# A ViT block on one core: the third rounded parts copied from SBUF, waits for low parts split, scale products one step later, row loads one step earlier

## The chip, the cores and the metric

The kernel runs on one core of one Trainium2 chip. The metric is the device time of one execution in microseconds (us). Before the change the median of three runs is 933.1 us.

## The reference, cut to what matters

64 images of 3x128x128 become 4,096 tokens of 192 numbers by 16x16 patches. They pass 12-head attention, a gated attention unit (GAU), a shared feed-forward network and 8 experts of which each token takes two.

```python
t = conv(x, conv_w) + conv_b                          # 64 images x 64 tokens x 192
q, k, v = (t @ w.T + b for w, b in qkv)               # 12 heads of 16
h = softmax(q @ k.T * scale) @ v @ wo.T + bo
s = layernorm(h)
xn = layernorm(s) * ln_gamma + ln_beta
u, v, base = split(silu(xn @ uv_W + uv_b))
q, k = rope(base * gamma_qk + beta_qk)
h = h + s + (u * (relu(q @ k.T / L + bias)**2 @ v)) @ o_W + o_b
x = layernorm(h)
moe = sum over the two best experts of gate * (relu(x @ W1[e] + b1[e]) @ W2[e] + b2[e])
out = h + moe + 0.2 * (relu(x @ sW1.T + sb1) @ sW2.T + sb2)
```

## The kernel before, in words

The five engines run their own instruction streams, written out by hand. Semaphores order them: `then_inc` on the producer, `wait_ge` (or `least`, which leaves out a wait for zero) on the consumer. A wait at the head of an engine's stream holds up everything behind it.

**Split numbers.** Many products are made from rounded numbers. `Packed` holds four tiles of an operand of 192 rows: `hi` (first 128 rows, rounded), `lo` (what the rounding left), `both` (rows 128 to 191 rounded on 64 partitions, their low part on the other 64) and `rest` (rows 128 to 191 rounded once more, with bias rows). `product` (line 139) issues five matmuls over them. For tokens (`tok`) and normalised rows (`xn_t`) ScalarE (ACT) writes `hi`, `both` and `rest` from PSUM in `conv_out` and `xn_t_out`, and VectorE (DVE) writes the low parts in `tok_lo_out` and `xn_lo_out`.

**The first part** goes over 8 groups of 512 tokens (G = 8). `both(g)` is the body of a loop of 6 steps on each engine. It holds the attention of group g, the convolution and qkv products of group g + 1 and the GAU of group b = g - 1, interleaved. `front(0)` is its first, shorter form, and `last(7)` its last, in which the shared network of the first token halves is mixed in. In `both`, `gqk(b)` (scale products q k of the GAU, four matmuls) stands before `turn_att(g, 1)` (two transposes of an attention result) on TensorE (PE).

**The shared network** goes over 16 halves of 256 tokens (`hs`, `ys` on PE; `x_hi_out`, `hs_hi_out` on ACT; `x_lo_out`, `hs_lo_out`, `ys_out` on DVE). `x_lo_out` waits for all three parts of `x_hi_out`. During it GpSimd (POOL) sends the tokens' rows to the regions of their experts in memory (`send`, line 738), with the gates from `gates(batch)` on DVE, and loads the expert weights (`load_w2`).

**The experts** go over 39 slots of 256 or 128 rows (`slots`). SyncE (SP) loads each slot's rows (`load`, lines 564 and 566), PE turns them (`turn_x`, lines 1635 and 1636), ACT and DVE split them and the weights (`weights_and_x`), and PE makes `h` and `y`. The first two loads stand in SP's stream behind the loop over the halves. In that loop the last step issues `load_h2(15)`, which waits until `store(13)` has landed (`out_stored`).

```python
        for h in range(HALVES):
            ...
                load_h2(h)
                if h < HALVES - 1:
                    store(h - 1)
```

Of the kernel before, what the change touches and what calls it, by code (L numbers as in the profile page):

```python
# [16 lines left out]
F32 = mybir.dt.float32  # L17
# [4 lines left out]
ACT = mybir.ActivationFunctionType  # L22
# [142 lines left out]
def tower(nc, d, scope, psum):  # L165
# [318 lines left out]
    def _(sp):  # L484
# [99 lines left out]
        for h in range(HALVES):  # L584
            if h + 2 < HALVES:
                sp.wait_ge(x_hi, 3 * h + 3)
                sp.wait_ge(x_lo, 2 * h + 2)
                load_x3(h + 2)
            if h == 0:
                sp.wait_ge(proj_done, SUB * G)  # L590
                load_w1(0)
            else:
                load_h2(h)
                if h < HALVES - 1:
                    store(h - 1)
            if h in W1_LOADS:
                load_w1(1 + W1_LOADS.index(h))
        for (a, b), part in zip(PARTS, sent):
            for k in range(TOPK):
                sp.wait_ge(part[k], 16 * (b - a))  # L600
        sp.wait_ge(table_ready, 1)
        load(0, 0)
        load(1, 1)
        store(HALVES - 2)
# [21 lines left out]
    def _(pool):  # L626
# [161 lines left out]
        pool.wait_ge(shared_lo, 2)  # L788
        load_w2(range(4, NE - 1))
        pool.wait_ge(x_lo, 2 * (HALVES - 1))  # L790
        load_w2(range(NE - 1, NE))
# [43 lines left out]
    def _(act):  # L835
# [8 lines left out]
        def conv_out(g, j):  # L844
            if j == 0:
                act.wait_ge(conv_done, g + 1)
            else:
                act.wait_ge(chunk_done, KP * g + KP)
            least(act, v_done, 2 * g)
            for part in ([tok.hi[:]] if j == 0 else [tok.both[0:TAIL], tok.rest[0:TAIL]]):  # L850
                n = part.shape[0]
                act.activation(part, psum[0:n, j, :], ACT.Identity, bias=b_conv[0:n, j:j + 1]).then_inc(tok_hi, 1)

# [50 lines left out]
        def xn_t_out(g, j):  # L904
            act.wait_ge(xn_turned, 2 * g + j + 1)
            least(act, uv_done, 9 * g)
            for part in ([xn_t.hi[:]] if j == 0 else [xn_t.both[0:TAIL], xn_t.rest[0:TAIL]]):
                act.activation(part, psum[0:part.shape[0], 6 + j, :], ACT.Copy).then_inc(xn_hi, 1)

# [300 lines left out]
    def _(pe):  # L1210
# [205 lines left out]
        def both(g):  # L1416
# [3 lines left out]
            scores(g, 3)  # L1420
            proj(g, 0)
            gqk(b)
            turn_att(g, 1)
            uv(b, 6)
# [273 lines left out]
    def _(dve):  # L1698
# [27 lines left out]
        def tok_lo_out(g, j):  # L1726

            dve.wait_ge(tok_hi, 3 * g + (3 if j else 1))
            least(dve, v_done, 2 * g)
            hi, lo = (tok.both[0:TAIL], tok.both[TAIL:P]) if j else (tok.hi[:], tok.lo[:])  # L1730
            n = hi.shape[0]
            dve.scalar_tensor_tensor(lo, psum[0:n, j, :], b_conv[0:n, j:j + 1], hi.bitcast(F32), ALU.add, ALU.subtract).then_inc(tok_lo, 1)

        def xn_lo_out(g, j):

            dve.wait_ge(xn_hi, 3 * g + (3 if j else 1))
            least(dve, uv_done, 9 * g)
# [305 lines left out]
        def x_lo_out(h):  # L2043
            dve.wait_ge(x_hi, 3 * h + 3)
            least(dve, hs_done, HP * h)
            dve.tensor_tensor(xs_t.lo[:], x3_in[h % 2][:, 0, :], xs_t.hi[:].bitcast(F32), ALU.subtract).then_inc(x_lo, 1)
            dve.tensor_tensor(xs_t.both[TAIL:P], x3_in[h % 2][0:TAIL, 1, :], xs_t.both[0:TAIL].bitcast(F32), ALU.subtract).then_inc(x_lo, 1)  # L2047

# [73 lines left out]
        def last(g):  # L2122
# [41 lines left out]
            x_lo_out(2)  # L2164
            silu(g, 0)
            ys_out(1, (0,))
            silu(g, 1)
# [6 lines left out]
            silu(g, 4)  # L2174
            gates(0)
            logits_out(b)
# [232 lines left out]
```

## Time and profile before

| what | value |
|---|---|
| runs | 932.67, 933.1, 935.12 us; median 933.1 |
| profiled execution, its own time | 932.99 us |
| its span | 931.2 us |
| TensorE (PE) busy | 858.9 us, 92% |
| weight loads of TensorE (PEld) busy | 790.0 us, 85% |
| VectorE (DVE) busy | 583.5 us, 63% |
| ScalarE (ACT) busy | 454.0 us, 49% |
| GpSimd (POOL) busy | 316.8 us, 34% |
| mean granted clock of TensorE | 0.983 |

The span runs from the first to the last instruction, so 1.8 us of the time lie around it. TensorE is busy in nearly all of it, so what a wait costs is read from the gaps in its row of instructions. An idle time in brackets stands at the instruction that ended it, with the engine that released it. A granted clock of 1.00 is 2.4 GHz and 0.50 is 1.2 GHz.

### The profile page before, as it was taken

To read this page: it belongs to the slowest core of one execution; us is meant where nothing else is said; L and a number is where in the kernel's file an instruction comes from. 1 tells how busy PE (TensorE), PEld (TensorE's weight loads), DVE (VectorE), ACT (ScalarE), POOL (GpSimd) and SP (SyncE) were. 2 spreads that over 40 slices of the span, in tenths; PEclk is the share of its full clock that TensorE was granted. 3 is DMA by queue.
4 is the path that set the end of the run, shared out by engine and by line. 5 is a ranking of instruction groups with operands and counts; after the bars stand their busy time and mean duration, and the time that the engine had idled before them with its cause. 6 is when DMAs were issued, how large, how long until landed. Compare 5 with 4: busy or idle time off the path is not lost. (4 is left out here: it accounts for less than half of the span.)

```text
span 931.2 us, 18516 instructions
## 1 busy us (share of the span) xinstructions
PE 858.9 (92%) x5700; PEld 790.0 (85%) x5701; DVE 583.5 (63%) x1190; ACT 454.0 (49%) x922; POOL 316.8 (34%) x420
## 2 busy tenths in 40 slices
PE   5888999999989999999899999989999999999994
PEld 3667888888878787887889999879999999999994
DVE  3667868577685776867876578854444444444441
ACT  4445455354554536445544334345555555555551
POOL 3012022130211303113066377603444544444442
PEclk9999999999999999999999999999999999999997
DMA  7610033060320604822332489742333333333221
GB/s 253 199 69 1 1 124 133 0 255 0 153 102 0 255 0 175 305 99 88 105 108 84 145 280 305 251 163 52 46 49 51 50 49 50 51 51 52 38 38 18
DMA packets 53200, 98.85 MB, mean 106 GB/s; under 512 B 10163, under 2 KB 43541, under 8 KB 50197
## 3 DMA queue, kind: packets, MB, share of 16 engines
q1 hardware_dynamic: 36916, 77.87, 25.5%
q0 software_dynamic: 14448, 18.06, 10.5%
q10 hardware_dynamic: 1792, 2.36, 0.7%
q8 instruction: 24, 0.39, 0.2%
q14 instruction: 20, 0.16, 0.1%
HBM read 72.36 MB, written 48.40 MB: 130 GB/s over the span
## 5 line engine op out<-in xcount | busy, mean ns | idle before, releaser
L1676 PE MATMUL psum<-w_sb,h_t 128*128 x852 | 144.8, 326 | 0.0
L815 POOL DMA_INDIRECT out<-y_slot,tokens x71 | 111.3, 1568 | 95.0 <-ACT y_slot L1177 62.7
L1676 PEld LDWEIGHTS psum<-w_sb,h_t 128*128 128x128 f32 x852 | 137.5, 190 | 0.0
L657 POOL TENSOR_TENSOR coef<-coef,minus_half 128x4 f32<-128x4 f32 x8 | 8.2, 1021 | 246.6 <-DVE coef L1793 246.6
L139 PE MATMUL psum<-xs_t_hi,ws_hi 128*128 128x256 f32 (+1 forms) x291 | 83.7, 287 | 3.4 <-DVE xs_t_both L2047 2.1
L139 PE MATMUL psum<-xs_t_rest,ws_rest 97*128 97x256 f32 (+1 forms) x291 | 82.8, 284 | 0.0
L139 PE MATMUL psum<-xs_t_both,ws_both 128*128 128x256 f32 (+1 forms) x291 | 82.5, 284 | 0.0
L139 PE MATMUL psum<-xs_t_lo,ws_hi 128*128 128x256 f32 (+1 forms) x291 | 82.4, 283 | 0.0
L139 PE MATMUL psum<-xs_t_hi,ws_lo 128*128 128x256 f32 (+1 forms) x291 | 81.9, 282 | 0.0
L2261 DVE TENSOR_SCALAR h_t<-psum 128x512 f32<-128x512 f32 (+1 forms) x39 | 25.1, 644 | 76.6 <-PE psum L139 76.6
L738 POOL DMA_INDIRECT slot_rows<-w_sb,rows x64 | 65.9, 1030 | 19.6 <-issue 17.8
L1184 ACT ACTIVATE ws_hi<-w 128x768 fp32r x39 | 32.9, 844 | 76.6 <-PE psum L139 76.6
L1053 ACT ACTIVATE hs_hi<-psum 128x512 fp32r<-128x512 f32 x48 | 28.3, 597 | 71.0 <-PE psum L139 69.8
L809 POOL CAST tokens<-meta 128x1 uint32 (+1 forms) x71 | 36.9, 520 | 75.5 <-DMA out<-y_slot,tokens 46.6
L139 PEld LDWEIGHTS psum<-xs_t_hi,ws_hi 128*128 128x128 f32 x291 | 56.2, 193 | 4.6 <-issue 2.8
L1177 ACT ACTIVATE y_slot<-y_slot,meta 128x192 f32<-128x192 f32 x71 | 32.3, 455 | 53.5 <-DVE y_slot L2270 49.8
L877 ACT ACTIVATE probs<-probs 128x768 f32<-128x768 f32 x32 | 26.9, 841 | 63.2 <-DVE probs L1758 63.0
L1506 PE MATMUL psum<-ws_both,hs_hi 128*128 128x384 f32 x160 | 52.6, 383 | 4.7 <-DVE hs_lo L2054 4.6
L139 PEld LDWEIGHTS psum<-xs_t_hi,ws_lo 128*128 128x128 f32 x291 | 56.1, 193 | 0.0
L139 PEld LDWEIGHTS psum<-xs_t_rest,ws_rest 97*128 97x128 f32 x291 | 56.1, 193 | 0.0
L139 PEld LDWEIGHTS psum<-xs_t_both,ws_both 128*128 128x128 f32 x291 | 55.9, 192 | 0.0
L139 PEld LDWEIGHTS psum<-xs_t_lo,ws_hi 128*128 128x128 f32 x291 | 55.7, 192 | 0.0
(299 smaller groups left out, 2435.8 us busy)
## 6 DMA issues: line engine op xcount, KB each, us to landing
slot_rows<-pad_rows SPq DMA_DIRECT2D x8, 3104.0 KB, 14.3
w_sb<-patches SPq DMA_DIRECT2D x7, 1536.0 KB, 6.6
w<-w SPq DMA_DIRECT2D x8, 1152.0 KB, 8.8
x_slot<-slot_rows SPq DMA_DIRECT2D x32, 194.0 KB, 2.5
w_sb<-w POOLq DMA_DIRECT2D x8, 576.0 KB, 7.1
out_rows<-h_of_groups SPq DMA_DIRECT2D x16, 192.0 KB, 2.8
out<-out_rows SPq DMA_DIRECT2D x16, 192.0 KB, 3.4
h_of_groups<-h SPq DMA_DIRECT2D x6, 384.0 KB, 2.5
```

Of the source, the lines that this page charges most:

```text
L139: m = pe.matmul(out, stationary[i], moving[i], start=(i == 0), stop=(i == 4))
L657: step(pool.tensor_tensor(coef[:, 1, :], coef[:, 0, :], minus_half[:], ALU.pow))
L738: pool.indirect_dma_start(out=d["slot_rows"], out_offset=bass.IndirectOffsetOnAxis(ap=rows[:, k, t:t + 1], axis=0), in_=x3_all[:, t, :], i ...
L809: pool.tensor_copy(tokens[:, at:at + 1], meta[:, bass.ds(s, 1), j, 1]).then_inc(tokens_ready, 1)
L815: pool.indirect_dma_start(out=d["out"], out_offset=bass.IndirectOffsetOnAxis(ap=tokens[:, at:at + 1], axis=0), in_=y_slot[:, at, 1, :], in ...
L877: act.activation(x, x, ACT.Exp).then_inc(exp_done, 1)
L1053: act.activation(flat(hs_hi)[:, SLOT * 2 * b:SLOT * 2 * (b + 1)], psum[:, hs_bank(n), :], ACT.Relu).then_inc(hs_hi_ready, 1)
L1177: act.activation(y_slot[:, at, 1, :], y_slot[:, at, 0, :], ACT.Copy, scale=meta[:, bass.ds(s, 1), j, 0]).then_inc(y_ready, 1)
L1184: act.activation(ws1.hi[:], w1[:, bass.ds(e, 1), 0].rearrange("p a n -> p (a n)"), ACT.Copy).then_inc(w1_by_act, 1)
L1506: pe.matmul(*first, start=(c == 0), stop=False)
L1676: m = pe.matmul(psum[:, row_tiles(s)[j], 0:EMB], h_t[par][:, c, P * j:P * j + P], w2[:, bass.ds(e, 1), c, :].rearrange("p a n -> p (a n)") ...
L2261: dve.tensor_scalar(h_t[par][:, 2:4, 0:P * tiles(s)], h_chunks(1, s), 0.0, None, ALU.max).then_inc(h_by_dve, 1)
```

## The change

1. In `conv_out` and `xn_t_out` the `rest` tile is copied from the rounded `both` tile in SBUF and not from PSUM; ACT waits for its own `both` before it. The values are the same. DVE's low part of `both` waits for the second part (3g + 2) where it waited for the third (3g + 3).
2. `x_lo_out` waits for the first part for `lo` and for the second part for `both`, where it waited for all three. SP waits for all three already, and POOL gets such a wait of its own before the last `load_w2`.
3. In `both` on PE, `turn_att(g, 1)` stands before `gqk(b)`.
4. In `last` on DVE, `gates(0)` stands seven steps earlier, behind `silu(g, 0)`.
5. On SP, the waits for the sent rows and `load(0, 0)`, `load(1, 1)` stand before `load_h2(15)` and not behind it.

```diff
@@ SP
+            if h == HALVES - 1:
+                for (a, b), part in zip(PARTS, sent):
+                    for k in range(TOPK):
+                        sp.wait_ge(part[k], 16 * (b - a))
+                sp.wait_ge(table_ready, 1)
+                load(0, 0)
+                load(1, 1)
             if h == 0:
...
             if h in W1_LOADS:
                 load_w1(1 + W1_LOADS.index(h))
-        for (a, b), part in zip(PARTS, sent):
-            for k in range(TOPK):
-                sp.wait_ge(part[k], 16 * (b - a))
-        sp.wait_ge(table_ready, 1)
-        load(0, 0)
-        load(1, 1)
         store(HALVES - 2)
@@ POOL
         load_w2(range(4, NE - 1))
+        pool.wait_ge(x_hi, 3 * (HALVES - 1))
         pool.wait_ge(x_lo, 2 * (HALVES - 1))
@@ ACT, conv_out (xn_t_out has the same with ACT.Copy and xn_hi)
-            for part in ([tok.hi[:]] if j == 0 else [tok.both[0:TAIL], tok.rest[0:TAIL]]):
-                n = part.shape[0]
-                act.activation(part, psum[0:n, j, :], ACT.Identity, bias=b_conv[0:n, j:j + 1]).then_inc(tok_hi, 1)
+            part = tok.both[0:TAIL] if j else tok.hi[:]
+            n = part.shape[0]
+            act.activation(part, psum[0:n, j, :], ACT.Identity, bias=b_conv[0:n, j:j + 1]).then_inc(tok_hi, 1)
+            if j == 1:
+                act.wait_ge(tok_hi, 3 * g + 2)
+                act.activation(tok.rest[0:TAIL], tok.both[0:TAIL].bitcast(F32), ACT.Copy).then_inc(tok_hi, 1)
@@ PE, both
             proj(g, 0)
+            turn_att(g, 1)
             gqk(b)
-            turn_att(g, 1)
             uv(b, 6)
@@ DVE, tok_lo_out (xn_lo_out the same with xn_hi)
-            dve.wait_ge(tok_hi, 3 * g + (3 if j else 1))
+            dve.wait_ge(tok_hi, 3 * g + 1 + j)
@@ DVE, x_lo_out
-            dve.wait_ge(x_hi, 3 * h + 3)
+            dve.wait_ge(x_hi, 3 * h + 1)
             least(dve, hs_done, HP * h)
             dve.tensor_tensor(xs_t.lo[:], x3_in[h % 2][:, 0, :], xs_t.hi[:].bitcast(F32), ALU.subtract).then_inc(x_lo, 1)
+            dve.wait_ge(x_hi, 3 * h + 2)
@@ DVE, last
             silu(g, 0)
+            gates(0)
             ys_out(1, (0,))
...
             silu(g, 4)
-            gates(0)
             logits_out(b)
```

On SP, at the end of the halves, before the change (`out_rows<-h_of_groups` is `load_h2`, `out<-out_rows` is `store`, `x_slot<-slot_rows` is `load`):

```order
L544 DMA out_rows<-h_of_groups 128x384 [waits out_stored,h2_kept]
L548 DMA out<-out_rows 128x2x192 [waits shared_ready]
L544 DMA out_rows<-h_of_groups 128x384 [waits out_stored,h2_kept]
L564 TENSOR_LOAD slot_row [waits sent2_0,sent1_1,sent2_1,sent1_0,table_ready,sent0_1,sent0_0]
L564 ISA x2
L566 ISA
L566 DMA x_slot<-slot_rows 128x2x194
```

And after it, at the same place:

```order
L548 DMA out<-out_rows 128x2x192 [waits shared_ready]
L564 TENSOR_LOAD slot_row [waits sent2_0,sent1_1,sent2_1,sent1_0,table_ready,sent0_1,sent0_0]
L564 ISA x2
L566 ISA
L566 DMA x_slot<-slot_rows 128x2x194
L564 TENSOR_LOAD slot_row
L564 ISA x2
L566 ISA
L566 DMA x_slot<-slot_rows 128x2x194
L544 DMA out_rows<-h_of_groups 128x384 [waits out_stored,h2_kept]
```

The first two row loads have passed `load_h2(15)` and its wait for `store(13)`; they stand right behind the issue of `store(13)`.

On ACT, in the loop body, where `conv_out(g + 1, 1)` and `xn_t_out(g, ...)` stand, before:

```order
L852 ACTIVATE tok_both<-psum,b_conv_sb 64x512 [waits v_done,chunk_done]
L852 ACTIVATE tok_rest<-psum,b_conv_sb 64x512
L905 ISA
L88 REGISTER_ALU [waits xn_turned]
L908 ACTIVATE xn_t_hi<-psum 128x512 [waits uv_done]
L905 REGISTER_ALU
L908 ACTIVATE xn_t_both<-psum 64x512 [waits uv_done,xn_turned]
L908 ACTIVATE xn_t_rest<-psum 64x512
```

And after:

```order
L854 ACTIVATE tok_both<-psum,b_conv_sb 64x512 [waits v_done,chunk_done]
L856 ISA
L857 ACTIVATE tok_rest<-tok_both 64x512 [waits tok_hi]
L910 ISA
L88 REGISTER_ALU [waits xn_turned]
L913 ACTIVATE xn_t_hi<-psum 128x512 [waits uv_done]
L910 REGISTER_ALU
L913 ACTIVATE xn_t_both<-psum 64x512 [waits uv_done,xn_turned]
L915 ISA
L916 ACTIVATE xn_t_rest<-xn_t_both 64x512 [waits xn_hi]
```

Both `rest` copies keep their place, read the `both` tile, and wait for it.

On PE, in the loop body behind `proj(g, 0)`, before (the matmuls on `qk_t` are `gqk`, those on `att` are `turn_att`):

```order
L1212 MATMUL psum<-w_o_sb,att_t 128x192 [waits att_t_ready]
L1212 MATMUL psum<-w_o_sb,att_t 128x192
L1329 REGISTER_ALU [waits rope_ready]
L1212 MATMUL psum<-qk_t 128x128 [waits silu_ready]
L1212 MATMUL psum<-qk_t 128x128 x3
L1285 REGISTER_ALU
L1290 MATMUL psum<-consts_sb,att 96x128 [waits h1_ready,att_ready]
L1290 MATMUL psum<-consts_sb,att 96x128
```

And after:

```order
L1220 MATMUL psum<-w_o_sb,att_t 128x192 [waits att_t_ready]
L1220 MATMUL psum<-w_o_sb,att_t 128x192
L1293 REGISTER_ALU
L1298 MATMUL psum<-consts_sb,att 96x128 [waits h1_ready,att_ready]
L1298 MATMUL psum<-consts_sb,att 96x128
L1337 REGISTER_ALU [waits rope_ready]
L1220 MATMUL psum<-qk_t 128x128 [waits silu_ready]
L1220 MATMUL psum<-qk_t 128x128 x3
```

The two transposes have passed the four scale products and their waits.

## Rows read from the trace of the kernel before

**Rows 1.** Busy time in three stretches (us, engines, granted clock, DMA share).
```profile
375.50:393.00 17.50, 16.19 (x110) 14.64 (x109) 16.90 (x29) 8.00 (x18) 1.81 (x1) 1.00 0.85 295
...
616.50:619.90 3.40, 3.38 (x14) 3.33 (x15) 1.21 (x4) 1.64 (x4) 0.37 (x2) 0.52 0.15 43
700.00:800.00 100.00, 100.00 (x737) 100.00 (x736) 46.76 (x88) 55.00 (x115) 49.09 (x64) 1.00 0.33 48
```

**Rows 2.** Timeline of PE in one step of the loop (start, duration, operation, idle before).
```profile
385.25 1.16 PE L1212 MATMUL psum<-qk_t 128*128 128x128 f32 x8 [0.95 <-DVE v_nat L1810]
386.24 0.38 PE L1290 MATMUL psum<-consts_sb,att 128*96 128x128 f32 x2
...
393.26 0.49 PE L1212 MATMUL psum<-patch_hi,w_conv_hi 128*128 128x512 f32 x1 [0.35 <-DVE probs_t L1764]
...
409.65 0.47 PE L139 MATMUL psum<-tok_hi,w_qkv_hi 128*128 128x512 f32 x1 [0.36 <-DVE tok_both L1732]
...
418.65 0.47 PE L139 MATMUL psum<-xn_t_hi,w_uv_hi 128*128 128x512 f32 x1 [0.25 <-DVE h L1846]
```

**Rows 3.** Timeline of DVE in the same step.
```profile
405.50 0.38 DVE L1791 BATCH_NORM_AGGREGATE mean_var<-stats 128x2 f32<-128x6 f32 x4 [0.16 <-DVE stats L1785]
...
408.67 0.74 DVE L1732 SCALAR_TENSOR_TENSOR tok_both<-psum,b_conv_sb,tok_both 64x512 fp32r<-64x512 f32 x1 [0.32 <-ACT tok_rest L852]
...
414.34 0.68 DVE L1739 TENSOR_TENSOR xn_t_both<-psum,xn_t_both 64x512 fp32r<-64x512 f32 x1 [0.18 <-ACT xn_t_rest L908]
```

**Rows 4.** Timeline of ACT in the same step.
```profile
407.38 0.68 ACT L852 ACTIVATE tok_both<-psum,b_conv_sb 64x512 fp32r<-64x512 f32 x1
...
414.20 1.25 ACT L858 ACTIVATE q_a<-psum,head_mask_sb 128x512 f32<-128x512 f32 x2
...
420.09 0.60 ACT L916 ACTIVATE tanh<-psum 128x512 f32<-128x512 f32 x1
422.32 1.86 ACT L930 ACTIVATE x<-h,coef 128x192 f32<-128x192 f32 x4 [1.64 <-POOL coef L687]
```

**Rows 5.** Groups of ACT by form over the whole span (busy, mean ns of one).
```profile
L842 ACT ACTIVATE patch_hi<-w_sb 128x512 fp32r<-128x512 f32 x48 | 29.0, 626 | 26.1 <-PE psum L1212 23.9 <-DMA w_sb<-patches 2.1
...
L908 ACT ACTIVATE xn_t_rest<-psum 64x512 fp32r<-64x512 f32 x8 | 4.7, 586 | 0.0
```

**Rows 6.** Timeline of DVE in the first two groups.
```profile
25.31 0.25 DVE L1707 TENSOR_SCALAR rope_tab<-rope_sb,qk_gain_sb 128x64 f32<-128x64 f32 x1 [4.13 <-DMA b_gau_sb<-b_gau]
...
68.92 1.25 DVE L1799 TENSOR_SCALAR xn<-h,mean_var,coef 128x192 f32<-128x192 f32 x4 [2.20 <-POOL coef L665]
```

**Rows 7.** Timeline of DVE in the shared network, half 13.
```profile
590.10 0.43 DVE L2046 TENSOR_TENSOR xs_t_lo<-x_in,xs_t_hi 128x256 fp32r<-128x256 f32 x1 [0.22 <-ACT xs_t_rest L1045]
```

**Rows 8.** Timeline of POOL behind its first twelve sends.
```profile
524.26 1.75 POOL L683 TENSOR_TENSOR coef<-coef,minus_half 128x4 f32<-128x4 f32 x1 [11.96 <-DVE coef L1859]
```

**Rows 9.** Timeline of SP at the end of the halves.
```profile
603.79 0.39 SPq L548 DMA_DIRECT2D out<-out_rows  x1
612.35 0.33 SPq L544 DMA_DIRECT2D out_rows<-h_of_groups  x1
613.93 1.61 SPq L566 DMA_DIRECT2D x_slot<-slot_rows  x2
```

**Rows 10.** Timelines of PE, ACT and DVE at the first slot.
```profile
616.52 0.45 PE L1635 MATMUL psum<-consts_sb,x_slot 128*128 128x128 f32 x1 [3.56 <-DMA x_slot<-slot_rows]
...
621.87 0.39 PE L139 MATMUL psum<-xs_t_hi,ws_hi 128*128 128x256 f32 x1 [0.29 <-DVE hs_lo L2054]
...
613.88 0.84 ACT L1184 ACTIVATE ws_hi<-w 128x768 fp32r x1 [5.76 <-PE psum L139]
617.65 0.38 ACT L1186 ACTIVATE xs_t_hi<-psum 128x256 fp32r<-128x256 f32 x1 [2.93 <-PE psum L1636]
...
614.85 0.96 DVE L2279 TENSOR_TENSOR ws_lo<-w,ws_hi 128x768 fp32r<-128x768 f32 x1 [0.17 <-ACT ws_hi L1184]
618.59 0.42 DVE L2281 TENSOR_TENSOR xs_t_lo<-psum,xs_t_hi 128x256 fp32r<-128x256 f32 x1 [2.78 <-ACT xs_t_rest L1188]
```

More of the change, by code:

```diff
@@ L906, in xn_t_out @@
             least(act, uv_done, 9 * g)
-            for part in ([xn_t.hi[:]] if j == 0 else [xn_t.both[0:TAIL], xn_t.rest[0:TAIL]]):
-                act.activation(part, psum[0:part.shape[0], 6 + j, :], ACT.Copy).then_inc(xn_hi, 1)
+            part = xn_t.both[0:TAIL] if j else xn_t.hi[:]
+            act.activation(part, psum[0:part.shape[0], 6 + j, :], ACT.Copy).then_inc(xn_hi, 1)
+            if j == 1:
+                act.wait_ge(xn_hi, 3 * g + 2)
+                act.activation(xn_t.rest[0:TAIL], xn_t.both[0:TAIL].bitcast(F32), ACT.Copy).then_inc(xn_hi, 1)
         def tanh_of(g, k):
@@ L1734, in xn_lo_out @@
         def xn_lo_out(g, j):
-            dve.wait_ge(xn_hi, 3 * g + (3 if j else 1))
+            dve.wait_ge(xn_hi, 3 * g + 1 + j)
             least(dve, uv_done, 9 * g)
```

## The prediction

> **What bounds the kernel now.** I first read the busy time by stretches. In the expert slots TensorE (PE) is busy for 100 of 100 us at the full clock of 2.4 GHz [rows 1]: whatever is saved ahead of them comes off the end, and nothing inside them is touched. Ahead of them PE is mostly busy too, so I went through its timeline for the waits that stand in the six steps of the loop, and looked up on the releasing engine what was late. In a step (57.4 us long, and the six are alike) PE waits 0.36 us for the low part of the tokens (`tok_both` by DVE), 0.25 us for `h`, 0.95 us ahead of the scale products and 0.35 us for `probs_t` [rows 2]. The largest single wait in the places that the change touches is 3.56 us at the first slot, for the first row load [rows 10]. SP's timeline says why that load is late: `store(13)` is issued at 603.79, the next instruction, `load_h2(15)`, only at 612.35, since it waits for that store to land, and the row loads stand behind it, from 613.93 on [rows 9].
>
> **Third parts and finer waits in the loop.** ACT's work stays one copy for one copy. What moves is when DVE may make the low part of `both`. For tokens DVE sat idle for 0.32 us until ACT's `rest` was done, so it had finished `tok_lo` at 408.67 - 0.32 = 408.35 [rows 3]. ACT's `both` ends at 407.38 + 0.68 = 408.06 [rows 4], before that. So DVE starts at 408.35, 0.32 earlier, and ends at 409.09. The `rest` copy now starts when ACT has seen its own `both` finish. No row shows ACT waiting for itself; DVE does so in 0.16 [rows 3], and I take that. The copy out of SBUF costs 0.63, as the rounded patch copies [rows 5]. It ends at 408.06 + 0.16 + 0.63 = 408.85, still ahead of DVE's 409.09, so DVE releases PE, 0.32 us earlier, and of PE's 0.36 us 0.04 is left.
>
> For the normalised rows DVE waits 0.18 for `rest` [rows 3]; that goes. Behind `xn_t_both` on DVE stand the copies of q and k without a wait, and then `h`, for which PE waits 0.25 at 418.65 [rows 2]. PE now comes there 0.32 earlier, DVE 0.32 + 0.18 = 0.50 earlier. The matmul starts 0.50 earlier, with 0.07 of wait left. Both waits stand in all six steps: 6 x 0.50 = 3.0 us. What is behind `h` moves with it: its moments, POOL's coefficients, and ACT's `x` at 422.32, for which ACT waits 1.64 us [rows 4].
>
> ACT pays for this. Copies on ACT overlapped by 0.1; with a wait between them the `q_a` row at 414.20 comes 0.1 + 0.16 + 0.04 = 0.30 later, less the 0.32 by which all is earlier. The 0.04 is 626 less 586 ns, SBUF against PSUM as source [rows 5]. So ACT's copies and the `tanh` at 420.09 stay where they are, and the 1.64 us of idle time behind it [rows 4] covers that. If DVE's work behind the `tanh` were what the next exponentials wait for, the cover would be gone and the step would gain between 0 and 0.32. I take 0.50, since the row behind the `tanh` waits for POOL. Bounds for the six steps: 0 and 6 x (0.36 + 0.25) = 3.7 us.
>
> The Trainium skill (VectorE: DVE Perf Modes, Specifications) says that ScalarE sits closer to PSUM, which speaks against a copy out of SBUF. The trace agrees for the normalised rows, by the 0.04 us above. By the rule alone the change would lengthen ACT's work and gain nothing; by the row that price is hidden.
>
> In the first two groups the same waits go, but other things end last: DVE waits 4.13 us for the last weights from memory, and then 2.20 us for POOL's coefficients [rows 6]. I count nothing there; at most 0.4 us each.
>
> **Scale products one step later.** The two transposes take a place in the 0.95 us in which PE waits for `v_nat` ahead of the scale products [rows 2]. Behind the products they took some 0.14 us of issue (386.24 to the next matmul). But from 375.5 to 393.0 DVE is busy for 16.90 of 17.50 us [rows 1], without a wait, and PE waits for it again at 393.26, 0.35 us for `probs_t` [rows 2]. What PE saves at 386 it waits there. Value 0; bounds 0 and 6 x 0.14 = 0.8 us gained. If the attention result came late the scale products would wait behind the transposes; 0.95 us covers that.
>
> **Gates seven steps earlier.** POOL starts its sends some 3 us earlier, but behind the first twelve it waits 11.96 us for DVE's moments [rows 8]. The three small DVE instructions go into an idle time. Value 0.
>
> **Waits of the shared network.** DVE waits 0.22 us for `xs_t_rest` ahead of `xs_t_lo` [rows 7], a dozen times in all. PE does not wait for these parts but for `hs_lo`, which DVE makes after ACT's own copy. Only where DVE is behind does the 0.22 reach PE; half 13 is such a place, with two long DVE instructions ahead of `hs_lo`. Bounds 0 and 0.22; I take 0.1. POOL's new wait ends long before its last weight load matters.
>
> **Row loads.** They pass one load (two queue instructions, each with its register load) and its wait. By then the table is ready and the sends have landed, since POOL has gone on to its weight loads. So the first load is issued at 603.79 + 0.39 + about 1.3 (613.93 was 1.58 behind 612.35, with 0.33 for that issue [rows 9]) = 605.5, 8.4 us earlier. But its queue holds `store(13)`, which took until 612.35 to land beside POOL's weight loads. Early bound: it has landed when PE arrives at 616.52 - 3.56 = 612.96. Late bound: it starts only when that store has landed and takes what it took before, 616.52 - 613.93 = 2.59: 614.94. I take the middle, 613.9, as the weight loads run out at that time.
>
> What follows has another gate. ACT's `ws_hi` ends at 613.88 + 0.84 = 614.72, and before that ACT cannot split the rows; now it does so at 617.65, 1.13 after PE's first transpose, most of it at half clock [rows 10]. With the load at 613.9 the split starts at 614.7 to 615.0. DVE's `xs_t_lo` comes 0.94 behind it and not before `ws_lo` ends (614.85 + 0.96 = 615.81), so at 615.9 where it was 618.59 [rows 10]: 2.7 us. All DVE work behind it is unbroken, down to the `hs_lo` that releases PE at 621.87 [rows 10]. Value 2.7; bounds 614.94 + 1.13 = 616.07, hence 617.65 - 616.07 = 1.6, and 618.59 - 615.83 = 2.8. What stands behind: `load_h2(15)` now waits behind the row loads, but its rows are wanted only some ten us later.
>
> The Trainium skill (DMA: Bandwidth & Descriptors, Queues, rings and completion order) says that a DMA engine takes turns between the queues with work, a packet at a time. By it the row loads would move beside the weight loads, and the early bound, 2.8, holds. The store that took 8 us for 192 KB speaks for a queue that gets less than its turn.
>
> **Sum.** 3.0 + 0.1 + 2.7 = 5.8 us. The profiled execution took 932.99 us (span 931.2), 0.1 under the median of the runs, 933.1. So 932.99 - 5.8 = 927.2 us.
>
> **Rivals.**
> A. The clock. Behind the wait of 3.56 us the granted clock was 0.52 in 616.5 to 619.9 [rows 1], beside work that DVE held up anyway. The waits that are left at the first slot (PE stands until the load lands and again until `hs_lo`) may be followed by such a stretch in the first `h` products, where PE is what is late. 3.4 us at half clock cost up to 1.7 us: 928.9. For it: the wait is broken up, not gone. Against: less than half is left. The other way, low stretches that now stand elsewhere may go: down to 925.
>
> B. The row loads bring little, because their queue is starved longer than the late bound: 3.1 us gained, 929.9. For it: the 8.2 us of `store(13)`. Against: the weight loads run out.
>
> C. The loop gains nothing, because ACT or DVE, not `h`, sets the next step: 2.8 gained, 930.2. For it: ACT's 0.30. Against: its 1.64 us idle.
>
> D. The transposes count after all: 0.8 more, 926.4.
>
> E. The other side: ACT's wait for itself costs much more than DVE's 0.16. Its place is ahead of both `rest` copies; the price falls on `q_a`, `tanh` and the exponentials. It is covered until it eats the 1.64 us of idle time and the 0.32: about 2 us. To turn the 2.8 us gained elsewhere into 2.8 lost it must go 0.93 us beyond, 2.9 us in all; at 3.1 us the time is 932.99 - 2.8 + 6 x (3.1 - 1.96) = 937.0. No row shows such a wait.
>
> F. Nothing moves, 933: the gains of the loop and of the load are both taken up by waits behind them.
>
> **From this to the numbers.** Forecast 0.58, A's loss 0.13, B 0.09, C 0.09, D and a cleaner clock 0.05, E 0.03, F 0.03. A measurement of this kernel tells about 0.3%, 2.8 us, from no change: 930.3. Faster: 0.58 + 0.13 + 0.05 and two thirds of B and C, 0.88; with the chance that two of the losses meet, 0.83. Same 0.13, slower 0.04. The range takes in A, B and most of C above, and D with 1.7 us of clock below: 924.7 to 930.2.
>
> **What would show it.** Right: a loop step of 56.9 us for 57.4; no wait on `tok_both` above 0.1 us and about 0.07 on `h`; `probs_t` 0.5 for 0.35; ACT's `rest` copies some 0.16 behind the end of `both`; row load issued at about 8 us ahead of before, and a wait under 1.5 us in place of 3.56; first `h` product pair 2.7 us nearer to the end of the last `hs`. Wrong: a `rest` copy that ends after DVE's low part, a new wait behind `tanh`, a row load that lands after 615 on the old scale, or a half clock under the first `h`.

## The result and the profile after

The changed kernel takes 927.7 us (median, 926.24 to 928.78), the kernel before 934.76 us beside it on the same chip: a ratio of 0.9921, 95% interval 0.9899 to 0.9942, faster by 5.4 to 9.4 us. The forecast was 927.2. The profiled execution took 928.43 us with a span of 926.6, against 932.99 and 931.2 before: 4.6 us less.

Where the 4.6 us come from is read best by cutting both traces at the same instructions of TensorE (PE). The stretches are: one loop step; A, from the first GAU product of the last group (`uv(7, 0)`) to the first output product of half 13 (`ys(13)`), which is called the cut here; B, from the cut to the last `hs` product of the shared network; the wait for the first rows; slot 0. At the cut PE waits for DVE's low part of that half. First the changed kernel. The columns are busy time by engine (PE, its weight loads, DVE, ACT, POOL), granted clock, DMA share, GB/s.

```profile
139.17:196.03 56.86, 54.25 (x332) 46.53 (x332) 41.84 (x83) 28.91 (x58) 11.36 (x15) 1.00 0.28 102
...
476.42:595.98 119.56, 114.93 (x802) 110.32 (x802) 88.25 (x221) 50.34 (x108) 78.34 (x87) 0.97 0.66 209
595.98:609.32 13.34, 13.04 (x96) 12.40 (x96) 6.98 (x14) 3.67 (x8) 6.59 (x10) 1.00 0.73 249
609.32:611.77 2.45, 0.01 (x1) 0.03 (x1) 1.10 (x2) 0.84 (x1) 0.00 (x0) 1.00 1.04 404
611.77:619.70 7.93, 7.62 (x46) 7.41 (x47) 5.22 (x11) 3.71 (x8) 0.62 (x2) 0.78 0.40 130
```

The same five stretches of the kernel before:

```profile
137.24:194.66 57.42, 54.04 (x333) 46.67 (x333) 42.02 (x83) 28.78 (x58) 11.33 (x15) 1.00 0.27 103
477.20:597.71 120.51, 114.80 (x802) 110.23 (x802) 88.34 (x221) 50.62 (x109) 80.00 (x88) 0.97 0.65 208
597.71:612.96 15.25, 14.65 (x96) 13.98 (x96) 7.08 (x14) 3.33 (x7) 5.62 (x9) 0.89 0.79 278
612.96:616.52 3.56, 0.00 (x1) 0.03 (x1) 1.52 (x2) 0.84 (x1) 0.00 (x0) 0.98 0.53 131
616.52:624.38 7.86, 7.57 (x47) 7.29 (x48) 4.80 (x10) 3.71 (x8) 0.37 (x2) 0.79 0.24 67
```

PE at the cut, before and after:

```profile
597.71 0.41 PE L1506 MATMUL psum<-ws_both,hs_hi 128*128 128x384 f32 x1 [1.65 <-DVE hs_lo L2054]
...
595.98 0.41 PE L1514 MATMUL psum<-ws_both,hs_hi 128*128 128x384 f32 x1 [1.32 <-DVE hs_lo L2063]
```

A step is 0.54 us shorter (five steps: 2.69), A 0.95, B 1.91, the wait 1.11; slot 0 is 0.07 longer and what follows 0.08. The start, up to the first of these steps, is 1.93 us later, although that stretch gained a shorter token wait as well. 2.69 + 0.95 + 1.91 + 1.11 - 0.07 - 0.08 - 1.93 = 4.58. Two terms of that stood in no sum. One is the 1.93 of the start. The other is most of the 1.91: the same 96 matmuls keep PE busy for 14.65 us before, at a granted clock of 0.89, and for 13.04 at 1.00. So 1.6 us are clock, and the other 0.3 us are less idle time.

In the loop no wait is printed at the token rows nor at `h`, where PE stood 0.36 and 0.25 us [rows 2] (the view prints idle times above 0.15 us); the turned attention is ahead of the scale products, and `probs_t` is still waited for:

```profile
384.58 0.40 PE L1298 MATMUL psum<-consts_sb,att 128*96 128x128 f32 x2 [0.51 <-ACT h L900]
385.02 1.16 PE L1220 MATMUL psum<-qk_t 128*128 128x128 f32 x8
...
392.90 0.49 PE L1220 MATMUL psum<-patch_hi,w_conv_hi 128*128 128x512 f32 x1 [0.35 <-DVE probs_t L1772]
409.04 0.47 PE L139 MATMUL psum<-tok_hi,w_qkv_hi 128*128 128x512 f32 x1
417.90 0.47 PE L139 MATMUL psum<-xn_t_hi,w_uv_hi 128*128 128x512 f32 x1
```

ACT and DVE behind that, in the same step. ACT's third copy now starts 0.71 us behind the start of the second; before, 0.59 (407.97 against 407.38 [rows 4]). DVE's low part waits for nobody:

```profile
407.03 0.68 ACT L854 ACTIVATE tok_both<-psum,b_conv_sb 64x512 fp32r<-64x512 f32 x1
407.74 0.63 ACT L857 ACTIVATE tok_rest<-tok_both 64x512 fp32r<-64x512 f32 x1
413.79 1.24 ACT L863 ACTIVATE q_a<-psum,head_mask_sb 128x512 f32<-128x512 f32 x2
```
```profile
407.24 0.75 DVE L1740 SCALAR_TENSOR_TENSOR tok_lo<-psum,b_conv_sb,tok_hi 128x512 fp32r<-128x512 f32 x1 [1.51 <-ACT tok_hi L854]
408.03 0.74 DVE L1740 SCALAR_TENSOR_TENSOR tok_both<-psum,b_conv_sb,tok_both 64x512 fp32r<-64x512 f32 x1
```

At the first slot, SP's queue, and POOL beside it. The row load goes out at 603.67, ten us earlier than in [rows 9], 0.87 us behind the moment when POOL sees its last send landed (602.80). POOL then issues four weight loads, and the rows come only at 611.7:

```profile
600.48 0.40 SPq L548 DMA_DIRECT2D out<-out_rows  x1
603.67 1.60 SPq L566 DMA_DIRECT2D x_slot<-slot_rows  x2
605.67 0.35 SPq L544 DMA_DIRECT2D out_rows<-h_of_groups  x1
```
```profile
600.21 1.16 POOL L730 DMA_DIRECT2D w_sb<-w  x2
602.80 2.12 POOL L730 DMA_DIRECT2D w_sb<-w  x4 [1.44 <-DMA slot_rows<-w_sb,rows]
611.80 0.43 POOL L799 COPY meta<-x_slot 128x4 f32<-128x4 f32 x1 [6.88 <-DMA x_slot<-slot_rows]
```

### The profile page after: what moved, and what is told of

It is laid out like the page before. It is cut to its first block and busy times, and to the rows that moved or that the text cites. A ratio compares the mean times of both kernels' runs of the same rounds, so it can differ in the third digit from the quotient of the medians.

```text
span 926.6 us, 18529 instructions
## 1 busy us (share of the span) xinstructions
PE 858.7 (93%) x5700; PEld 787.6 (85%) x5701; DVE 581.8 (63%) x1190; ACT 455.4 (49%) x922; POOL 316.5 (34%) x420
```

## The experiments

Experiments 1 to 4 ran on one chip, 5 to 8 on a second and 9 to 12 on a third, each time with the kernel before beside them. All times are medians; "ratio" is against the kernel before. The profile figures of all of them are in one table behind the last experiment.

**1. The row loads alone.** The kernel before, with

```diff
+            if h == HALVES - 1:
+                for (a, b), part in zip(PARTS, sent):
+                    for k in range(TOPK):
+                        sp.wait_ge(part[k], 16 * (b - a))
+                sp.wait_ge(table_ready, 1)
+                load(0, 0)
+                load(1, 1)
```

and the same lines gone behind the loop.

> The kernel before with one edit: SyncE issues the row loads of slots 0 and 1 ahead of the store of half 13 and of the x load of half 15. Nothing is left out. Theory (landing held by the GpSimd queue): the loads are issued as soon as the last send has landed, near 604 us of the trace, but GpSimd's four loads of second-layer weights are on the DMA engines at that time, and the rows land 7 to 9 us after issue, near 612 to 613. TensorE's wait at the first slot falls from 3.56 us only to about 2.3 to 2.7, and the kernel gains 1.0 to 1.3 us. Rival (the forecast's term): the store was what held the loads, the wait falls under 1.5 us, and the gain is 2.7. Second rival: nothing but the clock changed hands at the first slot, the wait stays at 3.3 us or more, and the gain is under 0.4.

933.2 against 934.99 us, ratio 0.9972 (0.9945 to 0.9999). The wait is 2.26 us, as the first theory had it. Slot 0 takes 7.07 us instead of 7.86 as well: PE's clock did not fall there. And B, which the edit doesn't touch, was 13.63 for 15.25: this is clock alone, and PE's idle time in it is 0.60 us as before.

```profile
601.82:615.45 13.63, 13.03 (x96) 12.36 (x96) 7.07 (x14) 3.35 (x7) 6.58 (x10) 1.00 0.72 253
```

The gain of 1.8 us by the medians lies between the 1.0 to 1.3 of the first theory and the 2.7 of the rival, and the interval takes in both.

**2. The copies and their waits alone.**

```diff
-            for part in ([tok.hi[:]] if j == 0 else [tok.both[0:TAIL], tok.rest[0:TAIL]]):
+            part = tok.both[0:TAIL] if j else tok.hi[:]
...
+                act.wait_ge(tok_hi, 3 * g + 2)
+                act.activation(tok.rest[0:TAIL], tok.both[0:TAIL].bitcast(F32), ACT.Copy).then_inc(tok_hi, 1)
...
-            dve.wait_ge(tok_hi, 3 * g + (3 if j else 1))
+            dve.wait_ge(tok_hi, 3 * g + 1 + j)
```

and the same for the unit-length rows.

> The kernel before with the third rounded parts of the tokens and of the unit-length input copied from memory instead of PSUM, and VectorE waiting for two of ScalarE's three copies instead of all three. Nothing is left out. Theory from the trace of the changed kernel: a loop step falls from 57.4 to about 57.0, 0.39 us in each of six steps (0.25 at the token rows, 0.14 at the unit-length rows), total 2.3 to 2.4 us; ScalarE waits only 0.03 us for its own copy. Rival (the forecast's term): 0.50 in each step, total 3.0. Second rival: what is gained at the tokens comes back as a later q_a copy, total under 1 us.

932.52 us, ratio 0.9955 (0.9932 to 0.9978). A step is 56.98 us for 57.40: 0.42. The 0.03 us that I had read as ScalarE's wait for itself was the wrong reading (experiment 6).

**3. The turned attention alone.**

```diff
+            turn_att(g, 1)
             gqk(b)
-            turn_att(g, 1)
```

> The kernel before with turn_att(g, 1) ahead of gqk(b), and nothing else. Nothing is left out. Theory from the trace of the changed kernel: VectorE's copy of the turned probabilities, which waited 0.13 us for TensorE though the grouped view showed it unwaited, comes 0.13 us sooner, the convolution behind it too, and a step is 0.13 us shorter: 0.8 us over six steps. Rival (the forecast's term): nothing, since TensorE waits 0.35 us for those copies either way: a step of 57.4 us as before. Second rival: uv(b, 6) or gqk's reader comes later and a step is 0.1 us or more longer.

934.25 us, ratio 0.9984 (0.9958 to 1.001): too small for the runs to tell. The trace shows it: a step is 57.27, 0.13 shorter. Before, `v_nat` and `probs_t` on DVE start 0.60 us apart:

```profile
388.34 0.56 DVE L1810 SCALAR_TENSOR_TENSOR v_nat<-tanh,psum 128x384 f32<-128x384 f32 x1
388.94 0.56 DVE L1764 COPY probs_t<-psum 128x384 f32<-128x384 f32 x1
```

With this one edit they start 0.47 apart, as in the changed kernel:

```profile
389.41 0.55 DVE L1810 SCALAR_TENSOR_TENSOR v_nat<-tanh,psum 128x384 f32<-128x384 f32 x1
389.88 0.55 DVE L1764 COPY probs_t<-psum 128x384 f32<-128x384 f32 x1
```

So `probs_t` had waited 0.13 us for PE's transposes. The idle column doesn't show it. Without the wait the second row starts 0.08 us before the first one's printed end (0.47 apart, 0.55 long), and the wait leaves 0.04 us of idle time (0.60 apart, 0.56 long), which is too short to be printed.

**4. The finer waits of the shared network alone,** with POOL's new wait.

```diff
-            dve.wait_ge(x_hi, 3 * h + 3)
+            dve.wait_ge(x_hi, 3 * h + 1)
             dve.tensor_tensor(xs_t.lo[:], ...).then_inc(x_lo, 1)
+            dve.wait_ge(x_hi, 3 * h + 2)
```

> The kernel before with VectorE's low parts of the shared expert's x waiting for one and two of ScalarE's three copies instead of all three, and GpSimd's last weight load waiting for the copies as well. Nothing is left out. Theory from the trace of the changed kernel: the stretch from the first half of the shared expert behind the loop (477 us) to the end of the last half (612.96) is 0.5 to 0.9 us shorter, about 0.1 us for each half whose x is turned in a stretch where TensorE waits. Rival (the forecast's term): 0.1 us in all, no milestone of TensorE moves by more than 0.2. Second rival: the stretch is unchanged and what the changed kernel gained there came from the earlier gates or from the clock.

934.21 us, ratio 0.9979 (0.9954 to 1.0004). The shared network ends 2.58 us sooner, counted from the start of A: 0.67 in A and 1.91 in B, B as in the changed kernel. Then the rows aren't there, and the wait at the first slot grows from 3.56 to 4.51:

```profile
478.46:598.30 119.84, 114.88 (x801) 110.27 (x802) 89.72 (x221) 50.30 (x108) 77.69 (x87) 0.97 0.67 207
598.30:611.64 13.34, 13.05 (x96) 12.39 (x96) 6.98 (x14) 3.67 (x8) 6.59 (x10) 1.00 0.75 262
611.64:616.15 4.51, 0.00 (x2) 0.03 (x1) 1.52 (x2) 0.84 (x1) 0.00 (x0) 0.72 0.93 346
```

**5. The gates alone.** `gates(0)` seven steps earlier, nothing else.

> The kernel before with gates(0) earlier on VectorE, and nothing else. Nothing is left out. Theory (the forecast's term): GpSimd's long wait near 524 us takes it up, 12 us become 16, and no milestone of TensorE moves: 477 to 598 us takes 120.5 as before, total within 0.3 us. Rival: it is behind the 0.28 us by which the changed kernel is faster in that stretch than the kernel with finer waits alone (120.2 then). Second rival: it delays VectorE's work for the shared expert, 120.7 or more.

933.98 us, ratio 1.0001 (0.9973 to 1.0028). Nothing at the end. A was 121.52 us, 1.0 longer than before and by the letter what the second rival said (120.7 or more). Of that, 0.74 are a longer wait at the cut, 2.39 us. Experiment 6, which doesn't have the edit but ran on the same chip, had 2.11 there; the four others without finer waits, on other chips, had 1.64 to 1.68. So I don't put it down to the gates, but no run shows what it was.

**6. The copies from memory without the shorter waits.** The ACT half of experiment 2 alone.

> The kernel before with the third rounded parts copied from memory instead of PSUM, but VectorE still waiting for all three copies. Nothing is left out. Theory: the source of the copy is worth nothing by itself, what pays is VectorE's shorter wait; ScalarE waits 0.03 us for its own copy and reads 0.63 instead of 0.586 us, so the step is 57.4 to 57.55, the total 0 to 0.8 us slower. Rival (the contention of ScalarE and VectorE on the same PSUM bank is what costs): the step falls by 0.1 or more. Second rival: ScalarE's wait for itself costs 0.16 a time, the step is 57.6 or more.

937.21 us, ratio 1.0023 (1.0004 to 1.0043): slower. A step is 57.70, 0.30 longer, as the second rival had it. ACT's third copy starts 0.72 us behind the second instead of 0.59, so its wait for itself is worth 0.13 us, and DVE, which here still waits for it, waits 0.41 instead of 0.32 for the tokens [rows 3] and 0.36 instead of 0.18 for the unit-length rows:

```profile
410.98 0.74 DVE L1738 SCALAR_TENSOR_TENSOR tok_both<-psum,b_conv_sb,tok_both 64x512 fp32r<-64x512 f32 x1 [0.41 <-ACT tok_rest L855]
...
416.87 0.68 DVE L1745 TENSOR_TENSOR xn_t_both<-psum,xn_t_both 64x512 fp32r<-64x512 f32 x1 [0.36 <-ACT xn_t_rest L914]
```

The copy from memory costs, and only the wait that it allows to drop pays. The other half, finer waits over copies out of PSUM, wasn't tried: nothing would then order ScalarE's and VectorE's reads of the same PSUM tile.

**7. The weight loads out of the way.** The changed kernel, with

```diff
         pool.wait_ge(shared_lo, 2)
+        pool.wait_ge(x_slot_in[0], 16)
         load_w2(range(4, NE - 1))
```

> The changed kernel, with GpSimd's loads of the second-layer weights of experts 4 to 6 waiting until the rows of slot 0 have landed. Nothing is left out. Theory (the rows are slow because those weight loads share the DMA engines with them): the loads are still issued near 604 us, held there by the last send, but land 2 to 3 us later, near 606, before the last matmul of the shared expert (609.32 in the changed kernel); TensorE's wait of 2.45 us at the first slot is gone or under 0.5, and the kernel is 2.0 to 4.0 us faster than the changed one, that is 924 to 926. Rival: the rows take 8 us whatever is beside them (the scattered rows themselves), then the wait stays at 2.0 to 2.5 us and the time is that of the changed kernel. Second rival: the weights come late instead, TensorE waits at a second layer of a slot, and the gain is lost.

927.76 us, ratio 0.9916 (0.9887 to 0.9944): no faster than the changed kernel. But the place did what the theory said. The row load is issued at 603.63, as in the changed kernel, and has landed 3.6 us later, by the profile's time from issue to landing, instead of 8.0. POOL goes on at 608.18:

```profile
608.18 2.12 POOL L730 DMA_DIRECT2D w_sb<-w  x4 [6.92 <-DMA x_slot<-slot_rows]
```

PE has no wait for rows at all, and slot 0 begins 2.71 us sooner. It takes 9.92 us instead of 7.93, though. PE now waits for DVE, which is still busy with its output additions, and the half clock lies over the matmuls behind:

```profile
612.15 0.38 PE L1655 MATMUL psum<-xs_t_hi,ws_lo 128*128 128x256 f32 x1 [0.38 <-DVE ws_lo L2289]
...
614.97 0.39 PE L139 MATMUL psum<-xs_t_hi,ws_hi 128*128 128x256 f32 x1 [0.88 <-DVE hs_lo L2064]
```
```profile
609.06:618.98 9.92, 8.47 (x48) 7.52 (x47) 6.09 (x12) 4.42 (x9) 1.93 (x5) 0.83 0.80 279
614.90:618.90 4.00, 3.93 (x20) 3.93 (x21) 1.91 (x4) 0.00 (x0) 0.00 (x0) 0.57 0.62 200
```

The Trainium skill (DMA: Bandwidth & Descriptors, Queues, rings and completion order) says that a DMA engine takes turns between queues, a packet at a time. These runs agree in kind, from issue to landing: beside the four weight loads the rows take 8.0 us and still arrive, without them 3.6, and 2.5 in the kernel before, where they went out 11.3 us behind the first of the four. Two more kernels lie between: 6.7 us where they went out 4.2 us behind it (experiment 4), 5.1 where it was 6.1 (experiment 8).

**8. Everything but the row loads.** The changed kernel with the loads where they were.

> The changed kernel with the row loads put back behind the store of half 13, everything else kept. Nothing is left out. Theory: SyncE issues them about 8 us later than the changed kernel does, near 612, and they land 2 to 3 us later since the weights are through by then; the wait at the first slot is 4.5 to 5.5 us (the shared expert ends earlier and the rows don't), the time 1.1 to 2.2 us above the changed kernel's. Rival (the forecast's term): 2.7 above it. Second rival: nothing, the wait is 2.5.

930.51 us, ratio 0.9943 (0.9921 to 0.9965). The changed kernel did not run on this chip; its ratios elsewhere were 0.9921 and 0.9917, so the loads are worth 2.1 to 2.4 us, and the intervals overlap. In the profile the wait is 4.25 us and slot 0 takes 8.28, together 2.15 us more than in the first profile of the changed kernel and 3.90 more than in the second (experiment 12).

**9. Loads and finer waits together,** on the kernel before.

> The kernel before with the two edits that meet at the end of the shared expert: the finer waits of the x low parts and the earlier row loads. Nothing is left out. Theory (the two need each other): the finer waits cut TensorE's wait behind the last x turn from 1.65 to 1.3 us and the stretch behind it runs at the full clock, so that the shared expert ends 2.6 us sooner, and the loads let the first slot follow; from 477.20 us (or its like) to the first slot's first matmul 135.3 us against 139.3 before and 137.7 with finer waits alone, 3.9 us gained, more than the 1.6 and 2.9 of either alone but less than their sum. Rival: the gains add up to 4.5 or more. Second rival: the loads alone carry it, 136.4, and the finer waits add nothing.

931.4 us, ratio 0.9964 (0.9941 to 0.9986). From the start of A to the first slot 134.87 us, 4.45 less than before; my theory gave 3.9. The two alone gave 1.63 and 2.88, in sum 4.51, which looks as if they add. But 1.6 us of clock in B are in both of these, and only once in the 4.45. Without them the two alone gave 0.0 and 1.3, and together 2.8: the earlier loads let through what the finer waits had gained. So the two need each other, as the theory said; its number was too small. By the medians it is 1.8 and 0.8 us alone and 3.3 together, which these runs can't tell from a sum.

**10. DVE's bias addition later,** on the changed kernel.

```diff
-                if h == HALVES - 4:
+                if h == HALVES - 3:
                     shared_bias_to_experts()
```

> The changed kernel, with VectorE's bias addition of 1.75 us for the experts one half later (behind the low parts of half 14 instead of ahead of those of half 13). Nothing is left out. Theory: TensorE's wait of 1.32 us near 596 is VectorE being behind with its own queue, of which this addition is the longest piece; the wait goes and the shared expert ends 1.3 us sooner, but the rows of slot 0 land no sooner, so that the wait at the first slot grows from 2.45 to about 3.7 us and the time is within 0.3 us of the changed kernel's. Rival: the gain of 1.3 arrives at the end. Second rival: the wait near 596 stays and something else than VectorE's queue sets it.

928.51 us, ratio 0.9932 (0.9908 to 0.9957), against 927.14 for the changed kernel beside it. PE's wait of 1.3 us at the cut is gone; what is left of it are 0.29 us a few matmuls on and 0.55 one half on, where the addition now is. A and B together are 2.35 us shorter, 1.7 of them because one of A's two stretches at half clock is missing in this profile. The gain turns up as a longer wait at the first slot, 4.26 us for 2.45:

```profile
597.24 0.44 PE L1514 MATMUL psum<-ws_both,hs_hi 128*128 128x384 f32 x1 [0.29 <-DVE hs_lo L2063]
603.93 0.41 PE L1514 MATMUL psum<-ws_both,hs_hi 128*128 128x384 f32 x1 [0.55 <-DVE hs_lo L2063]
613.95 0.45 PE L1643 MATMUL psum<-consts_sb,x_slot 128*128 128x128 f32 x1 [4.26 <-DMA x_slot<-slot_rows]
```

**11. Bias later, weights late, and the last low parts first.** The edits of 7 and 10, and in DVE's program

```diff
-        ys_out(HALVES - 2)
         hs_lo_out(HALVES - 1)
+        ys_out(HALVES - 2)
```

> The changed kernel with three edits more: the bias addition one half later, GpSimd's weight loads of experts 4 to 6 behind the rows of slot 0, and VectorE's low parts of the last half ahead of its output additions of the half before. Nothing is left out. Theory: the shared expert ends near 608.0 instead of 609.3, the rows land at about the same time, the last half's low parts come 1.3 us sooner so that TensorE does not wait 0.88 us for them, and slot 1 starts 2.5 to 4 us sooner than in the changed kernel: 924 to 925.5 us. Rival: as with the late weights alone, a stretch at half clock that lay over the first slot's wait moves onto its matmuls and only 0.7 to 1 us arrives: 926.5 to 927.5. Second rival: the output additions behind the low parts hold TensorE or the stores, and the time is that of the changed kernel or worse.

924.48 us (921.54 to 925.8), ratio 0.9882 (0.9851 to 0.9913), beside 927.14 (925.24 to 928.5) for the changed kernel: 2.7 us faster, and the fastest version here. The intervals of the two ratios overlap; the medians and the trace speak for it. Two of the three edits together, or the last one alone, were not run, so that all three are needed is not shown. PE doesn't wait at the cut nor for rows, A and B together are 131.86 us for 132.90, and slot 0 is at full clock:

```profile
476.77:608.63 131.86, 127.89 (x898) 122.77 (x899) 95.39 (x234) 54.02 (x115) 82.23 (x93) 0.97 0.67 209
608.63:615.89 7.26, 6.70 (x48) 5.95 (x47) 5.42 (x12) 4.43 (x9) 3.06 (x6) 1.00 0.84 313
```

**12. The changed kernel again.**

> The changed kernel itself, unedited, beside the others on one chip. What it tells: how far one kernel's profile differs from run to run. Theory: from 139 us on, every milestone of TensorE lies within 0.3 us of the first profile once the start is taken out (steps 56.86, the stretch behind 596 us 13.34, the wait at the first slot 2.4), while the start (to 139 us) differs by 1 us or more, since the first wait for the turned keys and the first stretches at half clock differ even between kernels with the same start. Rival: the start is the same as in the first profile, and the 1.9 us by which it was later than before belong to the change. Median 927.7 within 0.7.

927.14 us, ratio 0.9917 (0.9888 to 0.9947). The steps (56.85) and the two stretches of the shared network come out within 0.03 us of the first profile. The start is 1.35 us shorter, and the first slot is different, which the theory did not have: PE's wait for the rows is 0.87 us shorter, and there is no half clock over slot 0.

```profile
475.02:594.60 119.58, 114.85 (x802) 110.29 (x802) 88.26 (x221) 50.43 (x108) 78.01 (x88) 0.97 0.66 209
594.60:607.91 13.31, 13.02 (x96) 12.37 (x96) 6.98 (x14) 3.58 (x8) 5.62 (x9) 1.00 0.81 284
607.91:609.49 1.58, 0.00 (x2) 0.03 (x1) 0.42 (x1) 0.66 (x1) 0.00 (x0) 1.00 1.02 400
609.49:616.54 7.05, 6.18 (x46) 5.85 (x47) 5.76 (x12) 3.90 (x9) 0.37 (x2) 1.00 0.40 125
```

**All profiles, cut at the same instructions of PE** (us). Start: to PE's first transpose of `x` in the loop. Step: mean of five. A, the cut and B: as above. Rows: wait at the first slot. Slot 0: its first matmul to that of slot 1.

| kernel | start | step | A | wait at cut | B | rows | slot 0 |
|---|---|---|---|---|---|---|---|
| before | 137.24 | 57.40 | 120.51 | 1.65 | 15.25 | 3.56 | 7.86 |
| changed | 139.17 | 56.86 | 119.56 | 1.32 | 13.34 | 2.45 | 7.93 |
| changed, again | 137.82 | 56.85 | 119.58 | 1.40 | 13.31 | 1.58 | 7.05 |
| 1 loads | 141.31 | 57.40 | 120.55 | 1.64 | 13.63 | 2.26 | 7.07 |
| 2 copies | 139.00 | 56.98 | 120.43 | 1.67 | 15.23 | 4.31 | 8.27 |
| 3 turn | 138.83 | 57.27 | 120.53 | 1.68 | 15.23 | 3.24 | 8.54 |
| 4 finer | 137.24 | 57.41 | 119.84 | 1.32 | 13.34 | 4.51 | 8.27 |
| 5 gates | 136.44 | 57.43 | 121.52 | 2.39 | 15.24 | 3.16 | 8.54 |
| 6 copy only | 138.28 | 57.70 | 118.56 | 2.11 | 15.23 | 3.19 | 8.62 |
| 7 late weights | 139.23 | 56.85 | 119.49 | 1.33 | 13.17 | 0 | 9.92 |
| 8 no loads | 137.86 | 56.84 | 119.52 | 1.37 | 13.33 | 4.25 | 8.28 |
| 9 finer, loads | 136.93 | 57.40 | 119.95 | 1.38 | 13.33 | 1.59 | 7.06 |
| 10 bias later | 140.67 | 56.84 | 116.53 | 0 | 14.02 | 4.26 | 8.25 |
| 11 all three | 139.64 | 56.84 | 118.00 | 0 | 13.86 | 0 | 7.26 |

A runs over two stretches at half clock, in the kernels before and changed from 490 to 500 and from 534 to 544 us (0.83 over each ten). Experiment 6 has neither of them and experiment 10 only the first, which shortens their A.

## Why the prediction held, point by point

The direction was right, and so was the mechanism of the copies and waits in the loop; the gain of 5.8 us came out as 7.1 (5.4 to 9.4). That the time was met to 0.5 us is partly luck. The forecast was counted down from 932.99 us, and the kernel before took 934.76 beside the changed one; from there it would have been 929.0. And errors in the terms offset each other. By the two profiles, without their starts, the loop gave 6 x 0.54 = 3.2 us for 3.0, the shared network 2.9 for 0.1, more than half of it clock, and the wait for rows and slot 0 together 1.0 for 2.7. The scale products and the shared network were priced too low, and the reason for the row loads' time was half wrong.

Of the signs that the prediction named, these came: the step of 56.9 us, no wait on `tok_both`, the row load some 8 us ahead (8.5 counted from the cut). These did not: `probs_t` stayed at 0.35 us, the `rest` copy started 0.03 and not 0.16 us behind the end of `both`, the wait for rows was 2.45 us and not under 1.5 (1.58 in the second profile), and the first `h` products that wait for `hs_lo` came 1.0 us nearer to the end of the last `hs`, not 2.7:

```profile
617.20 0.38 PE L139 MATMUL psum<-xs_t_hi,ws_hi 128*128 128x256 f32 x1 [0.31 <-DVE hs_lo L2063]
```

- **Copies and waits in the loop, 0.50 a step.** Right in mechanism, measured 0.42 (experiment 2). The two low parts of the tokens are 0.79 us apart on DVE where they were 1.07, so 0.28 of the 0.32 came, and 0.14 of 0.18 at the unit-length rows. The forecast let the second start where the first one's printed time of 0.75 us ends; it starts 0.04 us behind that.
- **ACT's wait for itself, 0.16.** Measured 0.13, as the extra distance between the starts (experiment 6). The price is hidden in the changed kernel and visible in experiment 6, so rival E's place is real; its size was not.
- **Scale products one step later, 0.** This step failed: 0.13 a step, rival D. The prediction took DVE to be busy "without a wait" in that stretch and said that what PE saves it waits for again. DVE's `probs_t` had a hidden wait of 0.13 us for PE itself, so DVE moved too and PE's 0.35 us stayed as it was. With the 0.42 it makes 0.55; the changed kernel shows 0.54.
- **Gates, 0.** Right in the time: experiment 5's ratio is 1.0001. POOL's long wait went from 11.96 [rows 8] to 16.06 us. That experiment's longer A stays open.
- **Finer waits of the shared network, 0.1.** Mis-sized: 0.67 and 0.56 in stretch A (experiments 4 and 9) and 0.3 in B, since DVE was behind at several halves, not at one. The changed kernel's A is 0.95 shorter; there a wait of PE for `v_nat` near 507 us, 0.40 before, is gone too, as it is with the copies alone (experiment 2), but not with the finer waits alone. And a second effect had no term: in B the half clock is gone, 1.6 us. In the six profiles with finer waits PE stood 1.32 to 1.40 us at the cut, in the two with the bias moved as well it did not stand there, and in all eight B ran at full clock. In five of the six profiles without them (1.65 to 2.39 us) B was 15.23 to 15.25. The one left over, experiment 1, waited 1.64 and had 13.63. So the clock fell in none of eight with 1.40 us or less at the cut, and in five of six with 1.64 or more; that the shorter wait is what keeps it up is argued from these, and no run shows what else decides it.
- **Row loads, 2.7.** The size is within what the runs tell, 2.1 to 2.4 us by the ratios of experiment 8, whose intervals overlap; the reason was partly wrong. Issue was forecast at 605.5 and landing at 613.9 on the old time scale; with the 1.73 us by which PE was ahead at the cut they were 605.4 and 613.5. That the issue fits is luck: `store(13)` went out at 600.48, 602.2 on the old scale and 1.6 us earlier than the forecast counted with, but the sends, which the prediction took as landed, held the loads back, the last of them until 602.80. And the landing was not held by `store(13)`: the load of half 15, which waits for that store, goes out at 605.67 right behind the row loads, so the store had landed within 5.2 us, 6 us before the rows. The rows were slow because of POOL's weight loads (experiment 7). They moved beside them, but the early bound that the prediction put on that, landing by 612.96, was missed by 0.5 us. That PE's wait stayed above the forecast 1.5 us is because the shared network, 1.91 us shorter in B, ended sooner than the rows landed.
- **Rival A.** Half true. The half clock at slot 0 came in the first profile of the changed kernel (7.93 us) and not in the second (7.05), 0.88 us and not 1.7. It lay between 611.8 and 615.5 us, over the shared network's last output products; slot 0's first `h` products start at 615.55. The other way of it, a low stretch elsewhere that goes, is what B shows, and it brought 1.6 us.
- **The first groups, 0.** No verdict can be had: the start took 136.44 to 141.31 us over the five kernels whose start is the same code (before, 1, 4, 5, 9), more than any term of the sum.

Late next, behind this change, are three things at the end of the shared network: DVE's own queue, the rows, DVE's output additions. Removing the second or the first alone gave nothing at the end (experiments 7 and 10); with all three removed 2.7 us came.

## What to carry to other kernels

Measure an engine's wait as the distance between the starts of neighbouring instructions, against the same pair where nothing is waited for: the idle column hid 0.13 us a step here. Ask of a transfer that is issued earlier what will be on the DMA engines then, and move the traffic that nobody is waiting for behind it. Where several late things meet at one point, one edit at a time can show nothing; take the next one's price from the trace and remove them together.

## What was not expected of the hardware

- One program's profiles differ by up to 1.35 us in their start and by 0.88 us in slot 0 (7.93 and 7.05), with the same work and the same waits in the loop to 0.01 us a step. In slot 0 a half-clock stretch (1.2 instead of 2.4 GHz) is what differs: 0.58 of full clock from 611.8 to 615.9 in one profile of the changed kernel, 1.00 at the same place in the other. In the start both have one such stretch, and 0.92 of the 1.35 us are a wait of PE for `k_a` near 31 us (3.73 and 2.81). A single profile tells half a microsecond in a loop well, and two microseconds at a place behind a wait badly.
- In four kernels (2, 4, 6, 10) such a stretch also lay in the last part of the loop, where the others have none: 0.64 from 457 to 463 us in experiment 2. There the part behind the fifth step took 55.90 us instead of 52.96, which hid that kernel's whole gain in its profile while its median showed it.
- The same row load took 2.5 to 8.0 us from issue to landing, by what POOL had put on the DMA engines around it.
